# Edge stages of a graph-attention kernel: fewer counters raised, one signal per pair

### What is the reference?

```python
src = jnp.concatenate([src0, ar]); dst = jnp.concatenate([dst0, ar])   # each node also has an edge to itself
for l in range(2):
    ...
    scores = jnp.einsum('ehd,ehd->eh', q[dst], k[src]) * scale
    m = jax.ops.segment_max(scores, dst, num_segments=n)
    ex = jnp.exp(scores - m[dst])
    z = jax.ops.segment_sum(ex, dst, num_segments=n)
    attn = ex / z[dst]
    agg = jax.ops.segment_sum(attn[:, :, None] * v[src], dst, num_segments=n)
    ...
```

### Which lines change?

`hold` waits for a counter and then raises a second counter, which nobody reads. In the edge stages its calls on SyncE, TensorE and ScalarE become plain waits, except the one in TensorE's `maxima`; those of GpSimd stay. Of the two distance rows of a block only the second now signals, and likewise of the two products of values and weights; the values that are waited for on these two counters are halved.

```diff
@@ SyncE, edges @@
-                    hold(sp, S["evac"], b + layer * NB + 1, S["sp_passed"])
+                    sp.wait_ge(S["evac"], b + layer * NB + 1)
...
-                        hold(sp, S["near"], k * (2 * G) + (layer * NB + G) * 2, S["sp_passed"])
+                        sp.wait_ge(S["near"], k * G + (layer * NB + G))
@@ TensorE, edges @@
-                        hold(pe, S["q_used"], n + 1, S["pe_passed"])
+                        pe.wait_ge(S["q_used"], n + 1)
...
-                    hold(pe, S["hot_q"], b0 + x + 1, S["pe_passed"])
+                    pe.wait_ge(S["hot_q"], b0 + x + 1)
@@ ScalarE, edges @@
-                        hold(act, S["q_ready"], n - 3, S["act_passed"])
+                        act.wait_ge(S["q_ready"], n - 3)
                     if i == 0:
-                        hold(act, S[f"pos_in{par}"], turn * 16 + (layer * (NGRP // 2) + 1) * 16, S["act_passed"])
+                        act.wait_ge(S[f"pos_in{par}"], turn * 16 + (layer * (NGRP // 2) + 1) * 16)
                     for a in range(2):
-                        sca.activation(hot_q[:, i % 4, a * P:(a + 1) * P], pos_b[:, par, i * P:(i + 1) * P], ACT.Abs, bias=row_of[:, a:a + 1]).then_inc(S["near"], 1)
+                        near = sca.activation(hot_q[:, i % 4, a * P:(a + 1) * P], pos_b[:, par, i * P:(i + 1) * P], ACT.Abs, bias=row_of[:, a:a + 1])
+                    near.then_inc(S["near"], 1)
...
-                    act.wait_ge(S["near"], n * 2 + 2)
+                    act.wait_ge(S["near"], n + 1)
...
-                        hold(act, S["agg"], n - 3, S["act_passed"])
+                        act.wait_ge(S["agg"], n - 3)
...
-                        hold(act, S[f"agg_out{i % 4}"], k * (G // 4 * 16) + (layer * (NB // 4) + i // 4) * 16, S["act_passed"])
+                        act.wait_ge(S[f"agg_out{i % 4}"], k * (G // 4 * 16) + (layer * (NB // 4) + i // 4) * 16)
@@ VectorE, edges @@
-                    tt(val[:, 0:2], val[:, 0:2], w[:, 0:2].to_broadcast([P, 2, DH, H]), ALU.mult).then_inc(S["weighed"], 1)
+                    tt(val[:, 0:2], val[:, 0:2], w[:, 0:2].to_broadcast([P, 2, DH, H]), ALU.mult)
...
-                    v.wait_ge(S["weighed"], n * 2 + 2)
+                    v.wait_ge(S["weighed"], n + 1)
```

### What did one profiled run look like?

How to read it: one execution, slowest core, us unless ns; L and a number is a source line. 1 busy time by engine, 2 the same in 40 slices (tenths; PEclk the granted TensorE clock), 3 DMA queues, 4 the chain that set the end, 5 groups by cost and what they waited for, 6 DMA issues and landing times. The chain is left out here.

```text
span 3839.6 us, 37354 instructions
## 1 busy us (share of the span) xinstructions
PE 2269.0 (59%) x7207; PEld 1535.9 (40%) x7208; DVE 2484.9 (65%) x3957; ACT 1328.0 (35%) x3895; POOL 1842.5 (48%) x1938
## 2 busy tenths in 40 slices
PE   5634555555455555588854555555555555487898
PEld 3412333333333333365632333333333333365676
DVE  5766776777677787534435877776777777644333
ACT  1213443444344344222213444443444444222131
POOL 4055666666666666111036666666666666111000
PEclk8866666666676676699976766666766766689899
DMA  3365777777767766321246777776776767322101
GB/s 102 113 177 164 210 210 206 210 208 206 209 205 210 212 203 202 95 69 60 76 132 191 211 210 210 211 209 202 212 208 200 213 196 211 97 61 61 47 31 34
DMA packets 293455, 623.31 MB, mean 162 GB/s; under 512 B 52005, under 2 KB 163805, under 8 KB 293284
## 3 DMA queue, kind: packets, MB, share of 16 engines
q0 software_dynamic: 149904, 471.38, 42.2%
q1 hardware_dynamic: 143380, 150.27, 12.3%
HBM read 526.62 MB, written 94.78 MB: 162 GB/s over the span
## 5 line engine op out<-in xcount | busy, mean ns | idle before, releaser
L746 POOL DMA_INDIRECT ring<-kv_table,stage_ix x1760 | 1679.9, 954 | 994.9 <-issue 542.6
L992 PE MATMUL bank<-qs,hot_q 128*128 x1760 | 722.6, 559 | 678.6 <-issue 350.6
L1005 PE MATMUL bank<-ring,hot_w 128*128 128x272 f32 x1760 | 694.0, 533 | 489.4 <-issue 289.0
L1902 DVE TENSOR_TENSOR ring<-ring,bank 128x1024 f32<-128x1024 f32 x440 | 532.3, 1210 | 571.9 <-issue 362.2
L992 PEld LDWEIGHTS bank<-qs,hot_q 128*128 128x128 f32 x1760 | 466.2, 277 | 859.6 <-issue 761.0
L1005 PEld LDWEIGHTS bank<-ring,hot_w 128*128 128x128 f32 x1760 | 414.4, 255 | 754.5 <-issue 497.9
L1907 DVE TENSOR_REDUCE s<-ring 128x32 f32<-128x1024 f32 x440 | 532.5, 1210 | 4.2
L1245 ACT ACTIVATE stage_o<-bank 128x272 f32<-128x272 f32 x440 | 167.6, 386 | 515.7 <-remote 299.5
L1230 ACT ACTIVATE s<-bank 128x8 f32<-128x8 f32 x440 | 78.0, 177 | 720.2 <-remote 398.7
L1220 ACT ACTIVATE hot_q<-pos_b,row_of 128x128 f32<-128x128 bf16 x880 | 303.8, 394 | 11.7 <-DMA pos_b<-rel_d 8.7
L1919 DVE TENSOR_TENSOR bank<-ring,bank 128x512 f32<-128x512 f32 x440 | 300.5, 683 | 0.0
(11 more groups left out here) (317 smaller groups left out, 2151.0 us busy)
## 6 DMA issues: line engine op xcount, KB each, us to landing
agg_d<-stage_o SPq DMA_DIRECT2D x440, 136.0 KB
ring<-kv_table,stage_ix POOLq DMA_INDIRECT x1760
pos_b<-rel_d SPq DMA_DIRECT2D x54, 256.0 KB
kv_table<-ring SPq DMA_DIRECT2D x50, 250.0 KB
h_dram<-ring SPq DMA_DIRECT2D x15, 625.0 KB
ring<-h_dram SPq DMA_DIRECT2D x15, 625.0 KB
ring<-in_x_dram SPq DMA_DIRECT2D x10, 625.0 KB
ring<-kv_table SPq DMA_DIRECT2D x10, 625.0 KB
```

Source lines behind the costliest of these rows:

```text
L746: gps.indirect_dma_start(out=chunk[:, par * G + i, j, :], out_offset=None, in_=table, in_offset=bass.IndirectOffsetOnAxis(ap=stage_ix[:, p ...
L992: mm = ten.matmul(q_bank(third, i)[:, 0:QC], hot_q[:, i % 4, a * P:(a + 1) * P], qs[:, bass.ds(t * QC + a * QC, QC)], start=(a == 0), stop ...
L1005: mm = ten.matmul(b_acc[i % 2][:, lo - OWN:MC], hot_w[:, i % 4, :], chunk[:, s, j, lo:ROW], start=(j == 0), stop=(j == QD // 2 - 1), skip_ ...
L1902: tt(k_, k_, q, ALU.mult).then_inc(S["q_used"], 1)
```

### What were the times without the change?

| what | value |
|---|---|
| time, median of 3 executions | 3874.39 us (3865.78 to 3884.16) |
| the profiled execution: time / span | 3841.41 us / 3839.6 us |
| granted TensorE clock, mean over the span | 0.734 of full speed |
| VectorE / TensorE matmul / GpSimd / ScalarE busy | 65% / 59% / 48% / 35% |
| HBM traffic over the span | 162 GB/s |

### What did the forecast say?

GpSimd's gathers were taken to bound the two edge stages, capping the gain near GpSimd's waits for TensorE's sums; some 40% of 65 us, 26 us, off the kernel before gave 3848 us, range 3790 to 3886 us.

### What happened to the run time?

About level: a run takes 0.31% less time than it did.

The changed kernel takes 3863.72 us, median of 19 executions, against 3874.39 us for the kernel before, also of 19. The ratio is 0.9969 with a 95% interval of 0.9960 to 0.9977: 0.31% faster, which is 12 us of 3874 (9 to 15 us by the interval). One of the 19 executions of the changed kernel, 4319 us at a granted clock of 0.53, fell into a slow state and is left out of the ratio. What can be compared is how the time of a stage is made up, and there too a difference of some ten us between two traces need not be the change's.

What follows compares the result with a forecast made beforehand.

Steps and rivals of the forecast that it cites:

- The gathers as the pace: Both edge stages: GpSimd's gathers set the pace; in the second, 848 us busy plus its waits make 1331 of 1400 us.
- GpSimd is seldom kept waiting by the engines that lose instructions: Second edge stage: only 33 us of GpSimd's waits are ended by TensorE's sums, 160 us from outside.
- The gain is some 40% of 65 us, 26 us: Both edge stages: GpSimd's waits for TensorE's sums, 33 us in one and about as much in the other, cap the gain.
- ScalarE's idle time ahead of its copy is in part the supply of its instructions, which a shorter stream eases: Second edge stage, copy at line 1230: part of ScalarE's 206 us idle is instruction supply, eased by a shorter stream.
- VectorE's 160 us without a releaser are gathers that have not landed: Second edge stage, ahead of line 1902: VectorE's 160 us of waits fit gathers not landed, and they stay.
- The way to the other side: Both edge stages: shifted instruction stream and earlier stores lengthen GpSimd's outside waits by a tenth, 32 us, giving 3906 us.

### Why was the prediction right on the pace and wrong on the size?

**The gathers as the pace: borne out.** The prediction took GpSimd's gathers for what sets the length of an edge stage, because GpSimd's busy time and waits add up to 1331 of 1400 us. That sum shows little by itself, as it counts the waits too; a run shows it. With a quarter of the gathers left out the kernel took 3395 us instead of 3843. The stretch from first to last gather of the second edge stage fell from 1289 us (1977 to 3267) to 1067 us (1753 to 2820) for 204 gathers fewer; at the 1.25 us from one gather to the next those are 255 us, and 222 of them came back. Whether it is the issue on GpSimd or the transfer of the rows that sets the pace this run does not separate, since it takes both away, and the granted clock of the stage rose with it from 0.67 to 0.71.

**"GpSimd is seldom kept waiting by the engines that lose instructions", 33 us in the stage: wrong.** The 160 us that the prediction set apart as ended from outside are waits for the same counter, the one that TensorE raises with its sums. Each of these 43 waits ended with a raise of that counter, 1.5 to 18.7 us after the end that the profile gives the last such matmul. So GpSimd waited 193 us of the stage for TensorE, and 405 us in both edge stages.

**"The gain is some 40% of 65 us, 26 us": the term that was mis-sized.** It measured 12 us (9 to 15), some 18% of the 65. The forecast of 3848 us was 16 us below the 3863.72 measured, which is inside its range, and the likeliest class was put wrong: 0.50 stood on faster by over 0.5%, 0.40 on within 0.5%, which came. The gain was to come from shorter waits of GpSimd for TensorE's sums, and in the trace after these are no shorter: 48 us against 33 by the name that the prediction used, 201 against 193 in the stage and 420 against 405 in both stages by the counter (two kernels with one engine's part of the change alone gave 421 and 435, so this is within what traces differ by). The 65 us took the other stage to be like this one, but by that name the two stages together gave 96 us, and the 40% had no row behind it.

The main cause of the measured outcome is that the change leaves the gathers as they are, 1100 of the 1289 us from first to last gather of a stage, and takes instructions from engines that run beside them. The number that shows it is the worth of the change itself, 12 us with all gathers and 51.6 us with three quarters of them, where the waits of GpSimd for TensorE's sums did fall, from 505 to 451 us in both stages. A step on TensorE can also be lengthened at little cost: with four more raises between VectorE's product and the query matmul, 0.13 us became 0.73 us in one block, and the kernel took only 0.23% more than the changed one, as in 368 of 434 blocks the load follows its product by more than 1 us anyway.

**"ScalarE's idle time ahead of its copy is in part the supply of its instructions, which a shorter stream eases": not borne out.** With ScalarE's raises alone removed the ratio was 0.9989 (0.9976 to 1.0002). The waits ahead of the copy that end from outside were 206 us before the change and are 187 us after it, but with the copy's other waits they are 363 and 365 us. These are the other waits before the change:

```profile
ACT s L1230 <- issue: 102.8, 25, 10.1
...
ACT s L1230 <- PE bank L992: 53.9, 33, 14.4
```

One wait from outside in the timeline of the kernel after (start us, us, engine, line, idle before):

```profile
2463.79 1.05 PE L992 MATMUL bank<-qs,hot_q 128*128 x4
...
2472.03 0.40 ACT L1246 ACTIVATE stage_o<-bank 128x272 f32<-128x272 f32 x1 [8.34 <-remote]
...
2481.09 0.18 ACT L1231 ACTIVATE s<-bank 128x8 f32<-128x8 f32 x1 [8.67 <-remote]
...
2481.31 1.22 DVE L1903 TENSOR_TENSOR ring<-ring,bank 128x1024 f32<-128x1024 f32 x1 [10.46 <-issue]
...
2483.33 0.94 POOL L746 DMA_INDIRECT ring<-kv_table,stage_ix  x1 [4.52 <-remote]
```

The DMA queues of the same kernel in the stretch of that wait, 2472 to 2481.1 us (packets, MB, share of the engines' time), are these two alone; neither queue that carries instructions moved a packet:

```profile
q0 software_dynamic: 577, 1.88, 70.7%
q1 hardware_dynamic: 144, 0.14, 4.3%
```

The copy reads the bank of a query matmul whose record ends at 2464.84 us (counted block by block), and still begins only at 2481.09. It was not short of instructions: the counter that TensorE raises with that matmul went up at 2481.07 us by the semaphore events of the trace, and the copy began 0.02 us later. In both traces every wait of the copy that ended from outside in this stage ended with a raise of that counter. So the raise is late against the record, and no row says what holds it. The Trainium skill, Perfetto Trace Analysis, section Tensor Engine Instruction, says that a TensorE end in a profile is estimated and not observed. No run here shows how far the estimate is off, so whether the matmul or its signal was late stays open.

**"VectorE's 160 us without a releaser are gathers that have not landed": wrong as to what ends them.** In the rows above VectorE starts 0.22 us after ScalarE's copy starts and 0.04 us after it ends, though the wait is listed as "issue": in this one the copy let it go. Both kinds of wait, for the copy and without a releaser, went from 275 us to 74 us (66 + 7) when a quarter of the gathers was left out, so the gathers are behind them; that they act by way of TensorE's and ScalarE's signals is read from the block above and not shown for the rest.

**The way to the other side**, outside waits of GpSimd a tenth longer and 3906 us, did not come: 152 us against 160, and these are waits for TensorE's sums.

**What carried the 0.31% is not settled to the part.** TensorE's part alone measured 0.9994 and ScalarE's alone 0.9989, each with an interval that holds 1; together they would be some 0.17%. SyncE's part and the signals once per pair were not tried alone.

### What carries over to other kernels?

Before counting the instructions that a change removes, ask whose wait they shorten: here the same removal was worth 12 us beside a gather stream that filled its stage, and 51.6 us once that stream was cut by a quarter. The longest stream of work in a stage is the one to work on first, here the gathers with 1100 of 1289 us. Busy time and waits of any engine add up to its stage, so they do not point it out, and a wait "from outside" is set apart only after a look at the counter it stands on: here it was TensorE's, 160 of 193 us. And a raise that costs nothing when taken away is not free: twelve more for a block on ScalarE cost 3.9%.

### What did the runs show of the hardware that was not expected?

A raise on ScalarE takes 17 ns at the median and is mostly hidden, but in the edge stages some take far longer. In the kernel with twelve more of them for a block 768 of 5,258 took over 0.3 us, 495 of those 768 over 0.7 us. In the kernel before it was 12 of ScalarE's 1,390, and with three quarters of the gathers and the same raises none. On SyncE, however, it was 38 of 586 and stayed at 35, so the full gather stream is not shown to be the cause; by what mechanism they come, no run here tells.

That the normal ones hide fits the Trainium skill, Advanced Engine Details and Errata, section Sequencer Loop: other engine instructions can be read and queued while a control instruction executes. The traces agree as far as the normal case goes: from the start of the copy to the end of the evacuation one block took ScalarE 2.34 us with the raises and 2.34 us without. The semaphore instructions of GpSimd and SyncE took 17 ns at the median too, and those of TensorE 51 ns.

Signalling once for a pair also took 336 register instructions off VectorE (6,405 to 6,069 instructions in the records, with 391 semaphore instructions in both). The value to wait for is now the block number plus one and no longer twice the block number plus two, which would explain it. No run prices these by themselves.
